# Four graph layers on eight cores: the step tables of all engines drawn up anew, with the same operations

### What does this kernel compute?

```python
def _L0_gnn_ref(features, graph, w, a1, a2):           # one head
    hidden = einsum('bni,io->bno', features, w)
    e = leaky_relu(hidden @ a1 + swapaxes(hidden @ a2, 1, 2), negative_slope=0.1)
    attn = softmax(where(graph == 0, -1e9, e), axis=-1)
    return elu(einsum('bij,bjo->bio', attn, hidden))

def _L1_gnn_ref(x, adj, Wq, Wk, Wv, Wo):               # 8 heads of 32
    q, k, v = heads(x @ Wq), heads(x @ Wk), heads(x @ Wv)
    scores = where(mask, einsum('bhnd,bhmd->bhnm', q, k) / sqrt(32), -inf)
    out = einsum('bhnm,bhmd->bhnd', softmax(scores, axis=-1), v)
    return relu(out) @ Wo

def _L2_gnn_ref(x, adj, W, a):                         # 8 heads, additive scores
    h = (x @ W).reshape(b, n, 8, 32)
    e = leaky_relu(s_i[:, :, None, :] + s_j[:, None, :, :], negative_slope=0.2)
    return elu(einsum('bijh,bjhd->bihd', softmax(where(mask, e, -inf), axis=2), h))

def _L3_gnn_ref(x, adj, Wq, Wk, Wv, Wg, bg):           # 8 heads of 32 and a gate
    c = attention as in layer 1, with Wq.T, Wk.T, Wv.T
    gate = sigmoid(concatenate([c, x], axis=2) @ Wg.T + bg)
    return gate * x + (1.0 - gate) * c

for ref in (L0, L1, L2, L3):     # written out in the reference
    h = maximum(layernorm(x), 0.0)
    x = x + ref(h, adj, ...)
```

### What does the change do?

No operation, tile, buffer or engine program is changed: only the tables. The five lists of steps are permuted (SyncE's stays as it was). MOVERS gives other transposed tiles to VectorE, but as many: 15, 7, 2 and 13 of 32 in the four attention steps, before and after. EDGES, which says who makes a ramp, is the same. LEAKS gives the slope of another tile of layer 0 to VectorE, one tile again. In GpSimd's list the bias comes after `stats:3`, the steps `xh` of the first graph of layer 3 come earlier (before `stats:5`, and before the `pc:5` steps), and the parts `xb` and heads `pc` are in another order. A token of `tr` in a list of an engine that does not move that tile does nothing, so many of the moved `tr` tokens have no effect. The diff, cut:

```diff
 TABLES = {
     "pe": """
-w0:0 ht:0.0 ht:0.1 v0:0.2 v0:0.3 v0:0.1 v0:0.0 s2:0 ht:1.0 ht:1.1 v0:1.3 v0:1.2 v0:1.0 tr:0.1 v0:1.1 tr:0.0 s2:1
+w0:0 ht:0.0 ht:0.1 v0:0.3 v0:0.1 v0:0.2 s2:0 v0:0.0 ht:1.0 ht:1.1 v0:1.2 v0:1.3 tr:0.1 v0:1.1 v0:1.0 tr:0.0 s2:1
...
-qk:2.0.0 qk:2.0.1 pv0:1.3 vp:2.0 vp:2.1 sc:2.1 sc:2.9 sc:2.0 sc:2.8 sc:2.2 tr:2.1 sc:2.3 qk:2.1.0 sc:2.4 tr:2.9
+qk:2.0.0 qk:2.0.1 pv0:1.3 vp:2.0 vp:2.1 sc:2.0 sc:2.9 sc:2.1 qk:2.1.0 sc:2.3 sc:2.8 tr:2.9 sc:2.11 sc:2.2 tr:2.1
...
-rb:7.0 tr:7.29 sc:7.31 tr:7.25 sc:7.26 sc:7.28 tr:7.30 tr:7.27 pv:7.2 tr:7.24 tr:7.28 ga:7.0 tr:7.26 tr:7.31 cn:7.0
-rb:7.1 pv:7.3 ch:7.0 gate:7.0 ga:7.1 ch:7.1 gate:7.1
+tr:7.18 rb:7.0 tr:7.27 sc:7.28 tr:7.25 sc:7.31 sc:7.26 tr:7.29 tr:7.30 pv:7.2 tr:7.24 tr:7.28 ga:7.0 tr:7.26 tr:7.31
+cn:7.0 rb:7.1 pv:7.3 gate:7.0 ch:7.0 ga:7.1 ch:7.1 gate:7.1
...
     "dve": """
...
-sc:3.14 rows:4 sc:3.11 rs:4 tr:2.19 tr:3.6 rt:4 sc:3.17 xp:4 maskt:0.1 sc:3.18 tr:3.15 tr:3.0 tr:3.10 xa:4.3 xa:4.0
-tr:2.31 sc:3.16 xa:4.2 sc:3.20 xa:4.1 sc:3.12 sc:3.22 sc:3.21 bc:4.0 sc:3.19 tr:6.30 bc:4.1 bc:4.2 ri:3.0 bc:4.3
+norm:4 qk:3.1.1 sc:3.9 sc:3.15 tr:3.7 sc:3.10 rows:4 tr:3.18 sc:3.11 rs:4 sc:3.14 tr:7.8 tr:3.21 tr:3.8 tr:3.6 xp:4
+sc:3.17 sc:3.21 sc:3.18 tr:3.23 rt:4 tr:7.9 maskt:0.1 xa:4.2 xa:4.3 xa:4.0 tr:3.10 sc:3.16 sc:3.20 sc:3.12 xa:4.1
+sc:3.22 maskt:1.0 bc:4.0 sc:3.19 bc:4.1 bc:4.2 bc:4.3 tr:3.15 ri:3.0 bc:4.4 bc:4.5 bc:4.6 bc:4.7 sc:3.26 sc:3.29
...
     "pool": """
-stats:0 stats:1 stats:2 bias:0 stats:3 rb:2.0 rb:2.1 stats:4 rs:4 rt:4 xp:4 xb:4.3 xb:4.0 xb:4.2 xb:4.1 rb:3.0
-pc:4.0 pc:4.1 pc:4.3 pc:4.2 pc:4.4 pc:4.5 pc:4.6 pc:4.7 stats:6 rb:3.1 stats:5 rs:5 rt:5 xp:5 xb:5.0 xb:5.1 xb:5.2
-xb:5.3 xh:6.1 pc:5.0 pc:5.1 pc:5.2 pc:5.3 pc:5.4 pc:5.6 pc:5.5 pc:5.7 rb:6.0 xh:6.0 stats:7 rb:6.1 xh:7.1 rb:7.0
-rb:7.1 xh:7.0
+stats:0 stats:1 stats:2 stats:3 bias:0 rb:2.0 rb:2.1 stats:4 rs:4 rt:4 xp:4 xb:4.2 xb:4.3 xb:4.0 xb:4.1 rb:3.0
+pc:4.0 pc:4.1 pc:4.3 pc:4.2 pc:4.4 pc:4.5 pc:4.6 pc:4.7 stats:6 rb:3.1 xh:6.1 stats:5 rs:5 rt:5 xp:5 xb:5.2 xb:5.0
+xb:5.1 xb:5.3 xh:6.0 pc:5.0 pc:5.1 pc:5.3 pc:5.2 pc:5.4 pc:5.5 pc:5.6 pc:5.7 rb:6.0 stats:7 rb:6.1 rb:7.0 xh:7.1
+xh:7.0 rb:7.1
...
 MOVERS = {
     0: "addd",
     1: "aaad",
-    2: "aadddaadaadadaddadaadaadaaddddaa",
-    3: "aaaaaaddaadaaaaadaaaaaaaadaadada",
-    6: "aaaaaaaaaaaaaaaaaaaaaaadaadaaaaa",
-    7: "dadaadaaaaddadadaaddaadaaaaddaad",
+    2: "aaaddaadaaaadaddadaadadddaddddaa",
+    3: "aaaaaadddaaaaaaadaaaaaaaadaadada",
+    6: "aaaaaaaaaaaaaaaaaaaaaaaaadadaaaa",
+    7: "dddaadaaaaddadadaaddaaaaaaaddaad",
 }
...
-LEAKS = {0: "daaa", 1: "adaa"}
+LEAKS = {0: "aaad", 1: "adaa"}
```

More of the change, by code:

```diff
@@ L45 @@
     "pe": """
-w0:0 ht:0.0 ht:0.1 v0:0.2 v0:0.3 v0:0.1 v0:0.0 s2:0 ht:1.0 ht:1.1 v0:1.3 v0:1.2 v0:1.0 tr:0.1 v0:1.1 tr:0.0 s2:1
+w0:0 ht:0.0 ht:0.1 v0:0.3 v0:0.1 v0:0.2 s2:0 v0:0.0 ht:1.0 ht:1.1 v0:1.2 v0:1.3 tr:0.1 v0:1.1 v0:1.0 tr:0.0 s2:1
 pv0:0.1 tr:0.2 pv0:0.0 tr:0.3 pv0:0.2 tr:1.0 pv0:0.3 tr:1.2 pv0:1.0 tr:1.1 pv0:1.2 pv0:1.1 ht:2.0 tr:1.3 ht:2.1
-qk:2.0.0 qk:2.0.1 pv0:1.3 vp:2.0 vp:2.1 sc:2.1 sc:2.9 sc:2.0 sc:2.8 sc:2.2 tr:2.1 sc:2.3 qk:2.1.0 sc:2.4 tr:2.9
-sc:2.11 tr:2.2 sc:2.7 qk:2.1.1 sc:2.14 tr:2.0 sc:2.6 sc:2.13 ht:3.0 tr:2.3 tr:2.8 maskt:0.0 sc:2.5 tr:2.11 wa:0
@@ L50 @@
[L50 to L69, removed]
@@ L70 @@
-sc:7.16 tr:7.11 tr:7.8 pv:7.0 sc:7.20 tr:7.12 sc:7.21 tr:7.16 sc:7.22 sc:7.18 tr:7.15 sc:7.23 tr:7.13 cn:6.1 sc:7.19
-tr:7.17 tr:7.20 pv:7.1 sc:7.29 tr:7.21 sc:7.30 tr:7.23 sc:7.24 sc:7.27 tr:7.19 sc:7.25 tr:7.22 gate:6.1 tr:7.18
-rb:7.0 tr:7.29 sc:7.31 tr:7.25 sc:7.26 sc:7.28 tr:7.30 tr:7.27 pv:7.2 tr:7.24 tr:7.28 ga:7.0 tr:7.26 tr:7.31 cn:7.0
-rb:7.1 pv:7.3 ch:7.0 gate:7.0 ga:7.1 ch:7.1 gate:7.1
+qk:2.0.0 qk:2.0.1 pv0:1.3 vp:2.0 vp:2.1 sc:2.0 sc:2.9 sc:2.1 qk:2.1.0 sc:2.3 sc:2.8 tr:2.9 sc:2.11 sc:2.2 tr:2.1
@@ new lines @@
+sc:2.4 tr:2.0 sc:2.6 sc:2.7 tr:2.8 qk:2.1.1 sc:2.5 tr:2.3 tr:2.11 ht:3.0 sc:2.14 tr:2.4 sc:2.12 maskt:0.0 sc:2.13
+ht:3.1 sc:2.15 tr:2.6 tr:2.2 wa:0 tr:2.7 sc:2.17 sc:2.10 tr:2.5 sc:2.16 tr:2.14 sc:2.18 tr:2.13 pv:2.0 tr:2.12
+sc:2.20 sc:2.22 sc:2.21 tr:2.15 tr:2.17 qk:3.0.0 tr:2.10 tr:2.20 sc:2.25 qk:3.0.1 sc:2.24 tr:2.18 sc:2.19 tr:2.21
+rb:2.0 sc:2.27 sc:2.23 tr:2.16 sc:2.26 tr:2.22 pv:2.1 tr:2.19 sc:2.30 tr:2.25 sc:2.28 tr:2.23 sc:2.31 sc:2.29
+tr:2.24 sc:3.1 tr:2.27 pv:2.2 sc:3.5 tr:2.30 tr:2.26 sc:3.7 sc:3.4 tr:2.31 sc:3.2 tr:2.29 rb:2.1 tr:2.28 sc:3.0
@@ new lines @@
+sc:3.8 tr:3.1 pv:2.3 tr:3.4 sc:3.13 sc:3.3 y:2.0 tr:3.5 y:2.1 tr:3.2 qk:3.1.0 tr:3.0 tr:3.3 sc:3.6 qk:3.1.1 sc:3.10
+tr:3.7 ht:4.0 tr:3.8 sc:3.9 ht:4.1 sc:3.15 rows:4 vp:4.1 sc:3.14 sc:3.11 cols:4 vp:4.0 tr:3.6 sc:3.21 tr:3.9 sc:3.17
+tr:3.13 tr:3.10 maskt:0.1 tr:3.15 sc:3.18 vp:3.0 tr:3.14 sc:3.16 sc:3.20 vp:3.1 sc:3.12 tr:3.11 maskt:1.0 sc:3.22
+bc:4.0 pv:3.0 bc:4.1 tr:3.17 sc:3.19 ms:4.2 ms:4.0 bc:4.2 pc:4.0 bc:4.3 bc:4.4 pc:4.1 ms:4.1 ms:4.3 tr:3.20 pc:4.3
+bc:4.6 bc:4.5 bc:4.7 tr:3.12 pc:4.2 pc:4.4 tr:3.18 rb:3.0 pc:4.5 tr:3.21 sc:3.26 pc:4.6 sc:3.29 tr:3.16 sc:3.23
@@ new lines @@
+sc:3.31 pc:4.7 sc:3.24 sc:3.27 tr:3.22 tr:3.19 sc:3.25 pv:3.1 tr:3.27 tr:3.23 sc:3.30 tr:3.26 tr:3.24 sc:3.28
+tr:3.29 tr:3.31 pv:3.2 tr:3.28 tr:3.30 ht:6.0 ht:6.1 tr:3.25 qk:6.0.0 qk:6.0.1 rb:3.1 pv:3.3 maskt:1.1 y:3.0 sc:6.0
+sc:6.1 y:3.1 sc:6.2 tr:6.1 vp:6.0 sc:6.4 sc:6.11 tr:6.0 sc:6.3 tr:6.2 sc:6.6 ht:5.0 ht:5.1 tr:6.4 sc:6.7 rows:5
+vp:5.0 sc:6.9 cols:5 sc:6.5 vp:5.1 sc:6.8 sc:6.15 tr:6.6 sc:6.10 tr:6.11 bc:5.0 vp:6.1 tr:6.5 tr:6.3 qk:6.1.1 tr:6.7
+tr:6.9 sc:6.13 qk:6.1.0 sc:6.12 sc:6.14 pv:6.0 bc:5.1 tr:6.8 bc:5.3 bc:5.2 pc:5.0 ms:5.2 ms:5.3 ms:5.1 bc:5.4 pc:5.1
@@ new lines @@
+ms:5.0 sc:6.16 sc:6.18 pc:5.3 bc:5.5 tr:6.10 bc:5.6 bc:5.7 tr:6.12 pc:5.2 pc:5.4 pc:5.5 sc:6.20 tr:6.15 pc:5.6
+tr:6.14 sc:6.24 sc:6.22 pc:5.7 sc:6.17 tr:6.13 sc:6.25 sc:6.19 tr:6.16 sc:6.21 tr:6.18 sc:6.29 tr:6.20 pv:6.1
+tr:6.24 tr:6.22 tr:6.21 sc:6.23 tr:6.17 rb:6.0 sc:6.31 tr:6.19 sc:6.30 tr:6.25 sc:6.28 ht:7.0 tr:6.23 ht:7.1 sc:6.26
+qk:7.0.0 qk:7.0.1 sc:6.27 tr:6.26 vp:7.0 tr:6.29 qk:7.1.0 tr:6.31 tr:6.27 sc:7.0 sc:7.9 sc:7.1 tr:6.30 tr:6.28
+vp:7.1 sc:7.3 sc:7.2 sc:7.5 pv:6.2 sc:7.14 sc:7.11 tr:7.5 tr:7.1 sc:7.7 pv:6.3 tr:7.3 rb:6.1 sc:7.6 tr:7.9 tr:7.0
@@ new lines @@
+qk:7.1.1 sc:7.8 tr:7.14 tr:7.7 sc:7.10 sc:7.4 sc:7.12 tr:7.11 tr:7.2 gate:6.0 tr:7.6 cn:6.0 tr:7.12 sc:7.16 tr:7.10
+sc:7.17 tr:7.4 sc:7.15 sc:7.13 tr:7.8 pv:7.0 sc:7.20 tr:7.15 sc:7.22 sc:7.21 tr:7.16 cn:6.1 sc:7.19 tr:7.20 sc:7.23
+tr:7.13 sc:7.30 tr:7.17 sc:7.18 pv:7.1 sc:7.25 tr:7.21 tr:7.22 sc:7.29 sc:7.24 sc:7.27 tr:7.19 tr:7.23 gate:6.1
+tr:7.18 rb:7.0 tr:7.27 sc:7.28 tr:7.25 sc:7.31 sc:7.26 tr:7.29 tr:7.30 pv:7.2 tr:7.24 tr:7.28 ga:7.0 tr:7.26 tr:7.31
+cn:7.0 rb:7.1 pv:7.3 gate:7.0 ch:7.0 ga:7.1 ch:7.1 gate:7.1
@@ L74 @@
 """,
     "act": """
[L76 to L100, removed]
@@ L101 @@
-sc:7.19 tr:7.20 tr:0.1 tr:2.23 tr:7.17 sc:7.23 tr:7.21 tr:7.23 sc:7.30 sc:7.25 sc:7.18 sc:7.27 sc:7.29 sc:7.24
-tr:2.14 tr:3.28 rb:7.0 tr:7.29 tr:7.25 tr:7.30 sc:7.28 gate:6.1 sc:7.31 tr:1.3 sc:7.26 tr:7.24 bc:4.4 tr:7.26
-tr:7.10 rb:7.1 gate:7.0 tr:0.2 gate:7.1 tr:3.7
+ht:0.0 ht:0.1 v0:0.3 v0:0.1 v0:0.2 s2:0 v0:0.0 bc:5.0 ht:1.0 ht:1.1 e:0.1 v0:1.2 v0:1.3 e:0.0 v0:1.1 v0:1.0 e:0.2
+tr:3.16 s2:1 tr:0.0 e:0.3 pv0:0.1 e:1.0 pv0:0.0 elu:0.0 e:1.2 pv0:0.2 tr:1.0 pv0:0.3 elu:0.1 e:1.1 tr:1.2 pv0:1.0
@@ new lines @@
+tr:1.1 pv0:1.2 e:1.3 pv0:1.1 ht:2.0 bc:5.4 ht:2.1 elu:1.0 qk:2.0.0 qk:2.0.1 pv0:1.3 elu:1.1 bc:5.2 vp:2.0 vp:2.1
+sc:2.0 sc:2.9 sc:2.1 tr:2.9 sc:2.3 tr:2.1 sc:2.8 qk:2.1.0 tr:2.0 sc:2.6 tr:2.8 sc:2.11 qk:2.1.1 sc:2.4 tr:2.11
+ht:3.0 sc:2.2 sc:2.7 sc:2.14 tr:3.8 tr:2.6 sc:2.5 tr:2.2 sc:2.13 tr:2.5 sc:2.12 ht:3.1 bc:4.7 tr:2.13 sc:2.17
+sc:2.15 sc:2.18 sc:2.10 sc:2.20 sc:2.21 sc:2.16 tr:2.10 sc:2.22 qk:3.0.0 qk:3.0.1 sc:2.25 tr:2.18 tr:2.21 tr:7.5
+sc:2.19 rb:2.0 bc:4.2 tr:2.16 sc:2.24 sc:2.23 tr:2.19 tr:2.25 sc:2.27 sc:2.28 sc:2.30 sc:2.31 sc:2.26 sc:2.29
```

70 lines of the change are left out of this document (45 added, 25 removed).

### What did one profiled run look like?

How to read it: one execution, slowest core, us unless ns; L and a number is a source line. 1 busy time by engine, 2 the same in 40 slices (tenths; PEclk the granted TensorE clock), 3 DMA queues, 4 the chain that set the end, 5 groups by cost and what they waited for, 6 DMA issues and landing times.

```text
span 310.6 us, 7469 instructions; the slowest of 8 cores (308.0 to 310.6 us)
## 1 busy us (share of the span) xinstructions
PE 292.5 (94%) x2652; PEld 223.4 (72%) x2652; DVE 254.4 (82%) x630; ACT 217.8 (70%) x515; POOL 81.4 (26%) x138
## 2 busy tenths in 40 slices
...
DMA packets 14938, 20.68 MB, mean 67 GB/s; under 512 B 2355, under 2 KB 7734, under 8 KB 14902
## 3 DMA queue, kind: packets, MB, share of 16 engines
...
## 4 chain that ended last, share of the span: by engine, by line
PE 61%; DVE 12%; issue 4%; ACT 3%; DMA 2%; SPq 1%; POOL 1%; DVEq 0%; POOLq 0%; ACTq 0%
PE ptrans L1229 15%; PE pscore L1222 9%; PE pmisc L1192 7%; PE ptrans L1333 7%; PE pout L1256 7%; DVE probs L933 4%; PE pmisc L1316 3%; PE pmisc L1184 2%; PE pscore L1307 2%; PE pmisc L1307 2%; PE pmisc L1147 2%; DMA stack<-split 2%; DVE vx L994 2%; ACT probs L777 1%; PE pmisc L1270 1%
## 5 line engine op out<-in xcount | busy, mean ns | idle before, releaser
L933 DVE CUSTOM_DVE_ANT_0 probs<-pscore,mask 128x512 f32<-128x512 f32 x128 | 84.8, 685 | 22.8 <-issue 15.9
L777 ACT ACTIVATE probs<-probs,shift 128x512 f32<-128x512 f32 x128 | 91.2, 715 | 13.7 <-DVE shift L933 13.4
L1229 PE MATMUL ptrans<-ident,probs 128*128 128x128 f32 x544 | 78.8, 274 | 4.0 <-ACT probs_t L786 2.5
L1229 PEld LDWEIGHTS ptrans<-ident,probs 128*128 128x128 f32 x544 | 63.7, 140 | 20.5 <-issue 7.8
L786 ACT ACTIVATE probs_t<-ptrans 128x512 f32<-128x512 f32 x91 | 52.4, 591 | 13.6 <-PE ptrans L1229 12.5
L1222 PE MATMUL pscore<-stack 96*128 96x512 f32 x128 | 56.9, 485 | 4.8 <-DVE shift L933 3.4
L1014 DVE SCALAR_TENSOR_TENSOR edges<-pscore,steep_sj,edge_t 128x512 bf16<-128x512 f32 x60 | 40.1, 741 | 0.7 <-PE pscore L1323 0.5
L1222 PEld LDWEIGHTS pscore<-stack 96*128 96x128 f32 x128 | 22.9, 190 | 14.2 <-issue 6.3
L647 POOL COPY rb<-rinv 128x512 f32<-128x512 f32 x8 | 5.2, 652 | 100.1 <-DVE rinv L947 100.1
L579 POOL TENSOR_TENSOR rstd<-vare,power 128x4 f32<-128x4 f32 x8 | 8.6, 1079 | 78.5 <-DVE vare L882 78.5
L1256 PE MATMUL pout<-probs_t,val 128*32 128x256 f32 x480 | 28.8, 382 | 0.2 <-issue 0.2
...
## 6 DMA issues: line engine op xcount, KB each, us to landing
...
```

The lines of the kernel that those rows point to most:

```text
L777: sc.activation(buf[:, :], buf[:, :], ACT.Exp, scale=-1.0, bias=shift[g][:, step[2]:step[2] + 1], accum_out=sums[g][:, b, t, head:head + 1 ...
L933: vec.tensor_tensor_reduce(out=probs[turn(step, SCORES) % RING][:, :], in0=pscore[turn(step, SCORE_BANKS) % 3][:, :], in1=mask[g][:, t, :] ...
L1229: last = nc.tensor.transpose(dst[:, P * c:P * c + P], src[:, P * c:P * c + P], ident[:, :])
```

### What were the times without the change?

| what | value |
|---|---|
| time before, three runs | 313.31 us median (312.85 to 343.76) |
| profiled execution | 312.48 us, span of its slowest core 310.6 us |
| spans of the eight cores | 308.0 to 310.6 us |
| TensorE busy | 292.5 us, 94% of the span |
| VectorE busy | 254.4 us, 82% |
| ScalarE busy | 217.8 us, 70% |
| GpSimd busy | 81.4 us, 26% |
| chain that ended last | TensorE 61%, VectorE 12%, issue 4%, ScalarE 3%, DMA 2% |

### Faster or slower?

About level: a run takes 0.47% more time than it did.

The kernel after took 314.72 us (median of 8 runs, 314.04 to 315.12) against 313.19 us before in the same comparison: 1.0047 times the time before, 95% interval 1.003 to 1.0064. It is slower by about 1.5 us, where 312.0 us had been forecast, 1.3 us less than the 313.3 us before. The profiled execution took 314.75 us, with spans of 309.5 to 312.8 us. Medians here count every execution, while ratios and intervals leave out the few in which the cores of one die ran some per cent longer at a lower clock.

The account below looks back on a forecast made before the run. TensorE was taken to bound the kernel, busy 292.5 of 310.6 us. 313.3 less 2 (idle time), less 0.5 (contention), plus about 1.2 (new waits) gave 312.0 us, from 307.5 to 316.5 us.

Parts of the forecast that it names:

- the amounts of work stay and only waits, clock and contention can move the time: Whole kernel: no matmul is taken away, and VectorE moves as many transposed tiles as before; no size given.
- VectorE bounds the stretches of layer 2: Layer 2: VectorE at 97% and 95%, TensorE idle 2.2 and 3.9 us; about 2 us of all idle time can go.
- new waits would cost about 1.2 us: Static order of the lists: waits where real durations differ from the planned ones, about 1.2 us added.
- GpSimd beside VectorE is worth 0.5 us: Products in xp, 778 ns against 439 ns for a scaling: at most 2.7 us of contention, 0.5 us counted as gain.
- the clock counts 0: Ten microseconds from 236 us: clock 0.83 cost some 1.7 us; a closer order may spare it or lose it elsewhere.
- nothing is to be won from 246 to 300 us: Stretch from 246 to 300 us: TensorE has no idle time at all, so no gain.
- the way to the other side: Score banks and probability tiles: late ScalarE steps stall TensorE, four 1 us stalls, two 1.7 us low-clock stretches, 320.5 us; slower 0.05.

### Why was the prediction wrong?

**The main cause.** The kernel is slower because its new lists start one chain on GpSimd later. That chain combines the eight heads of layer 2, one after the other, in 16.8 us for each graph, and layer 3 of the graph cannot begin before it ends. After the change its start moved from 134.0 to 136.5 us in the first graph and from 209.8 to 212.4 us in the second (medians of the eight cores), since the last of the four products that the heads subtract from (steps `ms`) stood behind the second 0/1 product (`pc:4.1`, `pc:5.1`) on TensorE, and the reciprocal `ri:3.0` of the layer before, which GpSimd spreads ahead of its first head, behind one more 0/1 matrix on VectorE. Moving these steps back, and one product of the second graph (`pc:5.2`) forward so that the fourth head finds it ready, with everything else as changed, took the time from 1.0047 to 0.9944 of the kernel before (0.9925 to 0.9962): 1.0% or 3.2 us. With `ms` moved back alone it was 1.0024, with the reciprocal as well 1.002, which can't be told from it, and the early `pc:5.2` gave the rest. In the other direction, one `ms` product late in each graph of the unchanged kernel cost 1.0% (1.0099) by itself. The three places do not add up one by one: as long as the start is late, the late `pc:5.2` costs nothing, since the chain reaches it late anyway.

**How much of this is the clock.** Cores whose mean granted clock was at least 0.999 took 308.9 us before, 310.6 after, 309.9 with `ms` back, 309.6 with the reciprocal as well and 308.4 with `pc:5.2` early. So the whole loss of the change stands at the full clock. Of the 3.2 us that the three moves gave, about 2 are there too; the rest goes with a granted clock that fell less often, in none of eight profiled cores before the last microseconds, against four with the change alone. Why it fell less often no run shows.

**That the amounts of work stay and only waits, clock and contention can move the time: right.** TensorE had 2652 instructions in both kernels and was busy 294.3 us against 292.5.

**That VectorE bounds the stretches of layer 2, so that what matters there is its work and TensorE's idle time, of which about 2 us could go: the step that failed.** It was read from busy shares, 97% and 95% of VectorE, beside 20.4 of 40 and 21.6 of 36 us for GpSimd, and GpSimd's waits were put at nothing. But GpSimd's time there is mostly one closed chain, after an idle stretch in which it waits for its first operand. Half busy, it still set when the graph could go on: with one `ms` product late in each graph of the unchanged kernel, VectorE's work was the same and the time rose by 3.1 us. The chain of waits of the kernel before hid this. It gave GpSimd 1%, for the chain ended 0.4 us before VectorE, which still moved score tiles, came to the step that waits for it. After the change VectorE waited for the chain, and GpSimd had 10%. The 2 us of idle time did not go either: the idle time of TensorE on the slowest core was 18.1 us before, 18.5 us after, and 18.2 us with the three moves.

**That new waits would cost about 1.2 us: the term that was mis-sized, and on which the sign hung.** It was worked out from no row. The start of the chain alone came about 2.5 us later in each graph, and the three moves together were worth 3.2 us.

**That GpSimd beside VectorE is worth 0.5 us: right in mechanism, too small, and read from the wrong instructions.** It was judged by the products that both engines make of the same tile (L994), which stayed concurrent (778 ns before, 740 after). The gain lay elsewhere: the subtraction of parts (L999) fell from 948 to 789 ns, eight times, since its instructions now mostly stand ahead of GpSimd's, and the elu step (L1035) from 808 to 688 ns in the mean, since GpSimd's `xh` of the first graph (a maximum and a sum of 512 columns each) was moved away from it. With `xh` alone put back the kernel took 315.98 us, 1.0089 of before: the move had saved 1.3 us, of which 1.0 is seen as contention. The Trainium skill, GPSIMD Engine Reference, Key points, says that GpSimd shares its SBUF interfaces with VectorE and contends with instructions that have two SBUF inputs. The trace agrees: both groups read two SBUF tiles, and the score move (L933), which reads one of its operands from PSUM, kept its 685 ns.

**That the clock counts 0: right for the change as it stands.** The mean granted clock of the cores was 0.994 before and 0.995 after. With the three moves it was 0.999, so that the order of the lists can change it; that this could be worth more than a microsecond was not foreseen.

**That nothing is to be won from 246 to 300 us: right.** TensorE was busy 53.4 of 54 us, 0.6 less than before. On core 2 it waited up to 1.0 us for the stack transfer of the last score tiles, against 0.2 before; what this costs by itself was not measured.

**That the way to the other side was stalls of the score banks, four of 1 us and two low-clock stretches, at 320.5 us: it did not come.** The terms add 7.4 us to 313.3, which is 320.7. The slower kernel came by a way that was not listed. The measured 314.72 us lies between the bounds of 307.5 and 316.5 us, but these were wide enough for either sign and do not speak for the mechanism.

What was expected of the change was in part there: without the three misplaced steps it is faster than before by 0.56%, 1.8 us. That is not the idle time that was to go. At the full clock the two kernels are level (308.35 us against 308.5 on the same chip), although the elu step is 1.0 us shorter, and nearly all of the gain comes by the clock, which falls less often and had been counted 0.
